# Slot tables of a software-pipelined attention step set anew, and a table of its own for the norm products

## The diff under test

The steady plan gets other slots. Of the turns, chunk 1 goes from slot 8 to 7. Of the grams, chunk 1 goes from 10 to 9, chunk 2 from 11 to 12, chunk 3 from 14 to 15 and chunk 5 from 19 to 20. The pooling of chunk 2 goes from slot 7 to 6. The squares of chunks 0, 3 and 5 go from 3, 12 and 17 to 4, 14 and 19. The T blocks go from 7, 9, 11 to 6, 9, 10, the logits from 16 to 15. VectorE's norm products, which shared the table of the T blocks, get their own: 7, 10, 11. The waits of a turn on bank_f's readers, which were written out by chunk number, are now derived from the tables. The prologue's plan keeps its slots.

```diff
--- before.py
+++ after.py
@@ -44,24 +44,28 @@
 
 
         def __init__(self, slots, pools, shift, squares, turns, grams, group, split_gram, t, scores, logits, softmax,
-                     proj, value, splits):
+                     proj, value, splits, norms):
             self.slots, self.pools, self.shift, self.squares = slots, pools, shift, squares
             self.turns, self.grams, self.group, self.split_gram = turns, grams, group, split_gram
             self.t, self.scores, self.logits, self.softmax = t, scores, logits, softmax
-            self.proj, self.value, self.splits = proj, value, splits
-
-    steady = Plan(slots=UNITS, pools={0: 0, 3: 1, 7: 2, 9: 3, 10: 4, 14: 5, 17: 6, 20: 7}, shift=3,
-                  squares={3: 0, 7: 1, 9: 2, 12: 3, 15: 4, 17: 5, 20: 6, 22: 7},
-                  turns={5: 0, 8: 1, 9: 2, 12: 3, 14: 4, 17: 5, 20: 6, 22: 7},
-                  grams={8: 0, 10: 1, 11: 2, 14: 3, 16: 4, 19: 5, 22: 6, 23: 7},
-                  group=1, split_gram=3, t={7: 0, 9: 1, 11: 2}, scores={10: 0, 11: 1, 12: 2},
-                  logits=16, softmax=17, proj=19, value=21, splits={})
+            self.proj, self.value, self.splits, self.norms = proj, value, splits, norms
+
+        def before(self, j):
+
+            return max((u for u, k in self.turns.items() if k < j), default=-1)
+
+    steady = Plan(slots=UNITS, pools={0: 0, 3: 1, 6: 2, 9: 3, 10: 4, 14: 5, 17: 6, 20: 7}, shift=3,
+                  squares={4: 0, 7: 1, 9: 2, 14: 3, 15: 4, 19: 5, 20: 6, 22: 7},
+                  turns={5: 0, 7: 1, 9: 2, 12: 3, 14: 4, 17: 5, 20: 6, 22: 7},
+                  grams={8: 0, 9: 1, 12: 2, 15: 3, 16: 4, 20: 5, 22: 6, 23: 7},
+                  group=1, split_gram=3, t={6: 0, 9: 1, 10: 2}, scores={10: 0, 11: 1, 12: 2},
+                  logits=15, softmax=17, proj=19, value=21, splits={}, norms={7: 0, 10: 1, 11: 2})
     first = Plan(slots=17, pools={0: 0, 2: 1, 3: 2, 5: 3, 7: 4, 9: 5, 11: 6, 12: 7}, shift=2,
                  squares={4: 0, 5: 1, 6: 2, 8: 3, 9: 4, 11: 5, 12: 6, 14: 7},
                  turns={3: 0, 4: 1, 6: 2, 8: 3, 9: 4, 11: 5, 13: 6, 14: 7},
                  grams={4: 0, 6: 1, 8: 2, 9: 3, 11: 4, 13: 5, 14: 6, 15: 7},
                  group=0, split_gram=1, t={2: 0, 4: 1, 6: 2}, scores={5: 0, 7: 1, 8: 2},
-                 logits=10, softmax=11, proj=13, value=15, splits={12: 0, 14: 1})
+                 logits=10, softmax=11, proj=13, value=15, splits={12: 0, 14: 1}, norms={2: 0, 4: 1, 6: 2})
 
     with ExitStack() as ctx:
         def sb(name, shape, dt=F32):
@@ -405,23 +409,23 @@
                 nc.tensor.matmul(shift_bank(s)[:, 0:1], group_avg[:, :], chunk_sum, start=True, stop=True)\
                     .then_inc(shift_done, 1)
 
-            def turn(s, j):
+            def bank_f_reads(n):
+
+                p = steady
+                at = {blk: u for u, blk in p.scores.items()}
+                return ((at[0], s_read, NT * n + 1), (at[1], s_read, NT * n + 2), (p.logits, rows_read, n + 1),
+                        (p.proj, p1_lo_ready, NT * n + 1), (p.value, m_scaled, NT * n + NT))
+
+            def turn(s, j, u, plan):
 
                 pe.wait_ge(centred, NCH * s.b + j + 1)
 
                 bank = turn_bank(s, j)
                 if bank is bank_f:
 
-                    n = s.b - 1
-                    if j == 3:
-                        wait_count(pe, s_read, NT * n + 2)
-                    if j == 5:
-                        wait_count(pe, rows_read, n + 1)
-                    if j == 6:
-                        wait_count(pe, p1_lo_ready, NT * n + 1)
-                    if j == 7:
-                        wait_count(pe, m_scaled, NT * n + 3)
-
+                    for at, read, value in bank_f_reads(s.b - 1):
+                        if plan.before(j) <= at < u:
+                            wait_count(pe, read, value)
                     wait_count(pe, xT_lo_ready, NCH * s.b + j)
                 else:
 
@@ -458,7 +462,7 @@
                 if u in plan.grams:
                     gram(s, plan.grams[u])
                 if u in plan.turns:
-                    turn(s, plan.turns[u])
+                    turn(s, plan.turns[u], u, plan)
 
             def group_stats(s):
                 pe.wait_ge(stats_ready, s.b + 1)
@@ -596,7 +600,7 @@
             for j in range(NCH):
                 if j == 0:
                     shift(fixed(0))
-                turn(fixed(0), j)
+                turn(fixed(0), j, j, first)
                 if j >= 1:
                     gram(fixed(0), j - 1)
             gram(fixed(0), NCH - 1)
@@ -1058,8 +1062,8 @@
                     group_scale(s)
                 if u == plan.split_gram:
                     gram_low(s)
-                if u in plan.t:
-                    norm_products(s, plan.t[u])
+                if u in plan.norms:
+                    norm_products(s, plan.norms[u])
                 if u in plan.scores:
                     read_scores(s, plan.scores[u])
                     if plan.scores[u] == NT - 1:
```

## The computation

```python
def reference(x, qk_w, qk_b, v_w, v_b, proj_w, proj_b, temperature):
    B, C, H, W = 16, 384, 64, 64
    nh, hd = 12, 32
    xn = _gn(x)                                # 32 groups, eps 1e-5
    v = conv1x1(xn, v_w, v_b).reshape(B, nh, hd, H * W)
    x_ = xn.reshape(B, C, 32, 2, 32, 2).mean(axis=(3, 5))
    qk = conv1x1(x_, qk_w, qk_b).reshape(B, 2, nh, hd, 1024)
    q, k = qk[:, 0], qk[:, 1]
    q = q / maximum(norm(q, axis=-1), 1e-12)
    k = k / maximum(norm(k, axis=-1), 1e-12)
    attn = softmax(einsum('bhdn,bhen->bhde', q, k) * temperature[None], axis=-1)
    out = einsum('bhde,bhen->bhdn', attn, v).reshape(B, C, H, W)
    return x + conv1x1(out, proj_w, proj_b)
```

## The kernel as it stood

| | |
|---|---|
| median of 3 runs | 1433.73 us (1429.61 to 1434.29) |
| profiled execution | 1433.67 us, span 1431.9 us |
| TensorE matmuls (PE) | 1334.8 us busy, 93% of the span |
| VectorE (DVE) | 1072.0 us, 75% |
| ScalarE (ACT) | 873.5 us, 61% |
| GpSimd (POOL) | 208.4 us, 15% |
| mean granted TensorE clock | 0.981 |

### Its profile

The page is one execution under the profiler, slowest core; times in us unless marked ns, Lnnn a source line. Parts: engine busy times, 40 slices in busy tenths (PEclk is TensorE's granted clock), DMA queues, the critical chain, the costliest instruction groups (busy, mean ns, idle before and its releaser), DMA issues.

```text
span 1431.9 us, 23289 instructions
## 1 busy us (share of the span) xinstructions
PE 1334.8 (93%) x7275; PEld 1140.9 (80%) x7275; DVE 1072.0 (75%) x2286; ACT 873.5 (61%) x1385; POOL 208.4 (15%) x140
## 2 busy tenths in 40 slices
PE   5569999999999999999999999999999999999999
PEld 4557888888788878888788887888888888888887
DVE  7687777788777788777778777778777778776642
ACT  6446565657657576675656656575665656656454
POOL 2110110211111121111112111121111112111000
PEclk9769999999999999999999999999999999999999
DMA  9123354454534445353444534445453444533223
GB/s 341 51 71 119 125 172 138 133 170 140 179 125 144 152 148 171 123 175 116 147 157 140 181 128 147 157 141 166 124 163 125 154 148 141 182 127 118 74 102 126
DMA packets 109759, 205.49 MB, mean 144 GB/s; under 512 B 10032, under 2 KB 11184, under 8 KB 109616
## 3 DMA queue, kind: packets, MB, share of 16 engines
q1 hardware_dynamic: 109616, 203.73, 44.1%
HBM read 103.03 MB, written 100.66 MB: 142 GB/s over the span
## 4 chain that ended last, share of the span: by engine, by line
PE 74%; DVE 9%; issue 7%; DMA 6%; ACT 3%; SPq 0%; DVEq 0%; ACTq 0%
PE main L380 15%; PE main L382 14%; PE main L381 14%; DMA y<-staged 6%; DVE pooled L856 4%; PE bank_f L430 3%; PE bank_f L503 3%; PE bank_c L380 2%; PE gram_a L444 2%; PE bank_c L382 2%; PE bank_c L381 2%; PE bank_d L380 2%; PE bank_d L381 2%; PE bank_d L382 2%; PE bank_d L503 1%
## 5 line engine op out<-in xcount | busy, mean ns | idle before, releaser
L380 PE MATMUL main<-x_hi,m_hi 128*128 128x512 f32 x1152 | 471.1, 409 | 5.5 <-issue 4.5
L652 ACT ACTIVATE staged<-main,small 128x512 f32<-128x512 f32 x384 | 263.4, 686 | 348.5 <-PE main L382 318.8
L382 PE MATMUL main<-x_hi,m_lo 128*128 128x512 f32 x1152 | 450.5, 391 | 0.0
L381 PE MATMUL main<-x_lo,m_hi 128*128 128x512 f32 x1152 | 450.2, 391 | 0.0
L842 DVE SCALAR_TENSOR_TENSOR x_lo<-xs,small,x_hi 128x1536 fp32r<-128x1536 f32 x128 | 240.2, 1876 | 109.7 <-ACT x_hi L643 109.7
L369 POOL TENSOR_TENSOR pooled_sum<-pooled_sum,pooled 128x384 f32<-128x384 f32 x112 | 178.2, 1591 | 819.1 <-DVE pooled L872 819.1
L856 DVE TENSOR_REDUCE pooled<-xs 128x384 f32<-128x1536 f32 x128 | 223.4, 1746 | 41.9 <-DMA xs<-x 34.7
L382 PEld LDWEIGHTS main<-x_hi,m_lo 128*128 128x128 f32 x1152 | 216.4, 188 | 48.0
L380 PEld LDWEIGHTS main<-x_hi,m_hi 128*128 128x128 f32 x1152 | 217.3, 189 | 46.8 <-issue 6.5
L381 PEld LDWEIGHTS main<-x_lo,m_hi 128*128 128x128 f32 x1152 | 217.5, 189 | 39.1
L643 ACT ACTIVATE x_hi<-xs,small 128x1536 fp32r<-128x1536 f32 x128 | 201.4, 1573 | 0.0
(11 more groups left out here) (196 smaller groups left out, 2130.0 us busy)
## 6 DMA issues: line engine op xcount, KB each, us to landing
xs<-x SPq DMA_DIRECT2D x128, 768.0 KB, 5.6
y<-staged SPq DMA_DIRECT2D x384, 256.0 KB, 3.8
xs<-L_conv_qk_w SPq DMA_DIRECT2D x1, 1152.0 KB, 14.7
xs<-L_conv_v_w SPq DMA_DIRECT2D x1, 576.0 KB, 15.5
xs<-L_conv_proj_w SPq DMA_DIRECT2D x1, 576.0 KB, 10.9
small<-L_conv_temperature SPq DMA_DIRECT2D x4, 0.4 KB, 9.4
small<-L_conv_qk_b SPq DMA_DIRECT2D x2, 1.5 KB, 7.5
small<-L_conv_v_b SPq DMA_DIRECT2D x1, 1.5 KB, 5.6
```

Source lines behind the costliest of these rows:

```text
L380: nc.tensor.matmul(dst, lhs[0], rhs[0], start=start, stop=False, skip_group_check=skip)
L381: nc.tensor.matmul(dst, lhs[0], rhs[1], start=False, stop=False, skip_group_check=skip)
L382: return nc.tensor.matmul(dst, lhs[1], rhs[0], start=False, stop=stop, skip_group_check=skip)
L652: nc.scalar.activation(staged[:, u % STAGES, :], main_bank[u % 3][:, :], ACT.Identity, bias=bias[:, NT * s.parity + o:NT * s.parity + o + ...
```

## A guess before measuring

TensorE was taken to set the pace, with 2.96 us of transpose waits in each of 14 steps. About 2.3 us a step gained, with 0.6 lost: 14 x 2.3 = 32 us, 1402 us, range 1390 to 1421.

## Measured

The kernel now needs 2.4% less time.

The changed kernel took 1397.24 us (median of 4 runs, 1396.28 to 1398.08) against 1433.66 us before (4 runs): a ratio of 0.9755, 95% interval 0.9736 to 0.9774, 36.4 us less. The forecast was 1402 us.

The account below looks back on a forecast made before the run.

Parts of the forecast that it names:

- TensorE sets the pace: Steady steps: TensorE is busy for 93% of the span and lacks only a few short waits in each step.
- the turned scores: Moved a unit and a gram earlier, against the end of the score scaling: a wait of 0.2 to 0.4 us there.
- The first wait: Before transpose 2, about 1.6 us for VectorE's low half: expected to go with transpose 1 a slot earlier.
- The second wait: Transposes 5 and 6, 0.85 and 0.32 us for bank_f's reads: most goes with the logits one slot earlier.
- the projection: Expected to get as much wait again as the turned scores, 0.2 to 0.4 us.
- What is given back: New waits at the first T block, the turned scores and the projection: 0.6 us a step lost.
- the first T block: Moves from 724.72 to about 722.65, the low gram ready only at 722.83: some 0.2 us lost.

## Looking back

### Why the prediction was right

**The main cause.** TensorE sets the pace, and at two places in each of the 14 steps that have both a chain and an intake its transposes waited for VectorE, which works through its program in a fixed order. At the first place a pooling now fills VectorE's idle time; at the second TensorE now does a gram while VectorE is busy. Two table entries suffice for nearly all of it: with only the pooling of chunk 2 moved from slot 7 to 6, ahead of the norm products, the kernel took 1411.68 us (19.8 us less than before), with only the gram of chunk 2 moved from slot 11 to 12 it took 1415.05 us (16.4 us less), and with both 1398.25 us (33.4 us less), against 1397.24 us for the whole change. What the remaining moves add, 1 to 3 us, is within the intervals.

**TensorE sets the pace: right.** It was busy for 93% of the span, and of the 39.1 us for which the transposes into the shared bank (bank_f) waited none is left. Against that stand 7.2 us more before the turned scores and 0.8 us before the shift, which leaves 31.1; the span fell by 37.4 us. The prediction left out TensorE's clock: in three steady steps of the profiled execution before, a stretch at half clock (1.2 GHz) began at the end of a wait of 2.06 to 2.61 us or just behind it and lost 4.3 us in all, and the profiled execution after has none from 120 us on. That the shorter waits brought this about was not shown.

**The first wait, 1.6 us before transpose 2: right in size, partly in cause.** The prediction had it go because transpose 1 comes a slot earlier, with its low half ahead of the norm products and behind a pooling. It named VectorE's order as the reason, and that was right. But with transpose 1 alone a slot earlier the kernel took 1428.98 us, 2.5 us less: in the step that was read transpose 1 then stands 0.94 us for the previous low half, and transpose 2 still 0.26 us for the pooled chunk. VectorE lost the time by standing idle 1.33 us for the copied T block, with a pooling queued behind the norm products that needed nothing from it. The Trainium skill, page "TensorE: Matmul & The Clock Gate", section "Architectural detail: the array is 16× 32×32, not 1× 128×128", says that the queues of ScalarE and VectorE are strictly first in, first out. The trace agrees: put ahead of the norm products, the same pooling started right behind the x_lo split, with no idle time, and the low half came 1.42 us sooner after that split (6.31 us instead of 7.73). The wait of transpose 2 fell with it from 22.7 us over the span to 2.9. In the changed kernel T block 0, transpose 1 and the norm products move as well; whether these would do without the pooling's move was not tried.

**The second wait, before transposes 5 and 6: the step that failed.** The prediction said that the logits, one slot earlier, let VectorE read bank_f earlier. They did not. With the logits alone at slot 15 the kernel before took 1433.27 us, ratio 1.0000, and with the logits put back to slot 16 the changed kernel took 1396.17 us, no more than with them at 15. From the start of the x_lo split of chunk 5 to the start of the last read of bank_f for the logits VectorE took 14.37 us in the kernel before, in the changed one and with the logits moved alone, since scaling, low half, pooling, split and logits follow each other without a break. That stretch starts from the end of unit 11: the unit ended at 750.56, ScalarE evacuated it from 750.59 and began the high half of chunk 5 at 751.18, and the split, which needs that high half, began at 752.77. What removed the wait of transpose 5 is the gram of chunk 2, about 0.95 us of TensorE work, which used to lie before unit 11 and now lies behind it, while VectorE works. Moved alone, it cut the wait of the two transposes from 16.4 to 4.8 us.

The 4.8 us are transpose 6, 0.33 us a step. None of the kernels that were run was rid of them without a wait in another place. The projection's read of bank_f, which it waits for, starts 24.0 us behind that split before and after. With the two entries moved TensorE stood 5.0 us before transpose 6, in the changed kernel with the logits back at 16 it stood 4.1 us before the projection, and in the changed kernel 7.2 us more than before at the turned scores. That is why, as far as these rows show, the other moves gained next to nothing.

**What is given back: right in size.** The forecast was 0.6 us a step, 8 us in all. Of that, 0.2 us a step were put on the first T block; in the step that was read its first matmul starts 0.40 us after the last one of the unit ahead of it, where neighbours are 0.23 us apart, so 0.17 us. The turned scores were put at 0.2 to 0.4 us, and their row grew by 7.2 us over 14 steps, 0.5 us each (0.35 us in the step that was read). The projection, put at as much, gave nothing. A correct bound on this wait came from the same VectorE rows that should have shown that the logits can't be sped up: the end of the scaling was taken as fixed for the turned scores, and not for what follows it.

**The number: partly luck.** 32 us were forecast, 36.4 measured. The sum was built on the sizes of the waits and on the give-back, not on what would cure them, and the two moves that did cure them happened to be in the same change; with the logits as the only cure the second wait would have stayed in the time. The waits were read over seven steps, 2.96 us a step, where all fourteen have 2.79 (39.1 us), which is 2.3 us too much; the 4.3 us at half clock, which the sum did not have, lie on the other side.

### What to carry to other kernels

Here neither wait was cured by moving the instruction that was expected to free it (an earlier transpose 1, earlier logits). In a kernel of several software-pipelined streams, follow the releasing engine's own order back to where it last stood idle: put work that is ready in front of the instruction it idled for, and, where it has no idle time left from a fixed event on, move the pacing engine's filler behind that event. A row of waits that vanishes proves nothing by itself: with the logits moved alone 16.4 us vanished from the transposes and 17.3 us turned up before the turned scores, at the same total time.

### What was not expected

The new order makes VectorE's norm products longer, by 12.9 us in all, and no cost of it shows: with only the pooling and the gram of chunk 2 moved, where a product takes 998 ns, the kernel took 1398.25 us against 1397.24. Before and after:

```profile
L948 DVE TENSOR_TENSOR work<-t_full,w_full 128x768 f32<-128x768 f32 x48 | 46.5, 970 | 92.3 <-ACT t_full L697 92.3
```

```profile
L952 DVE TENSOR_TENSOR work<-t_full,w_full 128x768 f32<-128x768 f32 x48 | 59.4, 1238 | 10.0 <-ACT t_full L701 9.3
```

The idle time for the copied T block fell from 92.3 to 9.3 us, and one product takes 1238 ns instead of 970. In the step that was read those that grew run beside GpSimd's sum of the pooled chunk, as here in the changed kernel:

```profile
712.82 1.02 POOL L373 TENSOR_TENSOR pooled_sum<-pooled_sum,pooled 128x384 f32<-128x384 f32 x1 [3.81 <-DVE pooled L876]
```

```profile
713.12 1.53 DVE L952 TENSOR_TENSOR work<-t_full,w_full 128x768 f32<-128x768 f32 x1
```

Whichever comes second is late. Here the product starts 0.30 us behind the sum and takes 1.53 us, where it takes 0.96 alone. With only the pooling moved the product starts first, at 721.38, and keeps its 0.95 us, while the sum at 721.54 takes 1.67 us instead of 1.02:

```profile
721.54 1.67 POOL L369 TENSOR_TENSOR pooled_sum<-pooled_sum,pooled 128x384 f32<-128x384 f32 x1 [3.81 <-DVE pooled L872]
```

The Trainium skill, page "SBUF — State Buffer", section "SBUF: two separate sides", says that a VectorE instruction with two SBUF inputs and a GpSimd one that reads SBUF share a pair of ports as an exclusive lock, held for the whole instruction by the one that starts first. The trace agrees in which of the two is late, and to 0.15 us in how late: 713.84, where the sum ends, plus 0.96 is 714.80, and the product ended at 714.65.
